# A graph network on one core: one-hots moved to ScalarE in two phases, 272 scatters moved between gathers, registers loaded once per four slots

## The chip, the cores and the metric

One core of one Trainium2 chip. The time is that of the device for one execution, in microseconds (us).

## The reference

100,000 nodes with 64 features, 50,000 edges sorted by `dst`. Four graph layers, each with a residual; `h` is the normalized, rectified `x`.

```python
edge_index = stack([src, dst])
h = maximum(layernorm(x), 0); x = x + L0(h, ..., src, dst)   # two SAGE layers:
#   h @ W_self + (segment_sum(h[src], dst) * deg_inv) @ W_neigh + b, relu, twice
h = maximum(layernorm(x), 0); x = x + L1(h, edge_index)      # segment_sum(h[src'], dst'), roles swapped
h = maximum(layernorm(x), 0); x = x + L2(h, edge_index, edge_type, weight, self_loop_w)
#   per relation r: segment_sum(where(type == r, h[src] @ weight[r], 0), dst), + h @ self_loop.T, relu
h = maximum(layernorm(x), 0); x = x + L3(h, edge_weight, edge_index)  # weighted segment_sum
```

## The kernel before

Nodes lie in blocks of 512 (128 partitions x `C` = 4), 196 of them; edges in columns of 128, `T` = 392 columns, in 49 groups of `G` = 8. The stages follow each other with a barrier between them, and within a stage each engine has its own program and semaphores; nothing is reordered by a scheduler.

`place_edges` sorts the edges by `dst` (a = 0) and by `src` (a = 1). TensorE and VectorE rank each column (`climb`, `rank`, `heat`); after a group VectorE writes its target rows (`row`, L399), and GpSimd sends the columns of both tables, `load[a]`, to DRAM with one indirect DMA each (L150), 784 scatters. Beside that the first dense layer of all nodes is computed (`dense0`). After the last group VectorE works out the plan of slots (`slots`), and SyncE reads both tables back into `edges[a]` (L135). `tab[0]` is used by phases A, B, D and E, `tab[1]` by C alone.

Phases A and B are the two SAGE layers, C the second graph layer, D the relations, E the last. In `phase` GpSimd gathers the rows of all 392 columns into `far` (L675) and adds to `landed` once a group. The other engines walk over slots, one per step; a slot is a block and a window of `K` = 3 columns. `steps` writes out for each engine which stage of which slot comes in which step: `(placing, 7)` is placing for the slot 7 ahead. It unrolls `U` = 4 steps. In each step:

- VectorE makes `spread` (L858: rows x one-hot of the column of the block), and in A, B and D the one-hot `place` of the partition (L849). In C and E it makes only `rel` (L842), and ScalarE makes `place` from it (`placing`: three Abs into `apart`, one Relu).
- TensorE sums them (`front`, `ps_sum`), VectorE adds that to the running `agg` (L918), and in A and B scales (`mean`, L935) and adds the own term (`whole_sum`, L943).
- A only: TensorE turns that (`turn`), ScalarE rectifies it (`evacuate`, `A_turned`), TensorE multiplies with the next layer's weights (`product`: L721 and L723, `A_ps_mix`), ScalarE takes it out (`activate`, `A_made`), and stores it.
- B only: VectorE makes `xn` (L954), ScalarE's queue stores it.

The first window that needs group r + 1 of the gathers is that of iteration r (slots 4r to 4r + 3); VectorE waits for it in `spreading`:

```python
                elif u == 0:
                    until(dve, edge_scaled if edge_norm else landed, r + 2)
```

Each `relate` and each `spreading` first loads the number of its first column into a register, with `chunk_of` (L837).

Of the kernel before, what the change touches and what calls it, by code (L numbers as in the profile page):

```python
# [5 lines left out]
N, D, E, REL = 100000, 64, 50000, 8  # L6
# [19 lines left out]
FREED = 1024  # L26
FAR = 1.0e6
# [4 lines left out]
assert NP == NG and NB * BLK % (128 * PC) == 0 and 128 * T >= E and SMAX + LEAD + U <= SROOM <= 128 * J and NBP <= 256  # L32
# [31 lines left out]
def place_edges(nc, io, keepers):  # L64

    with ExitStack() as ctx:
# [14 lines left out]
        load = [sb(f"load{a}", [128, T, PW[a]]) for a in range(2)]  # L81
# [9 lines left out]
        row = sb("row", [128, 2, T], i32)  # L91
# [30 lines left out]
        def _(sp):  # L122
# [14 lines left out]
            sp.wait_ge(edges_in, 32)  # L137

        @block.gpsimd
        def _(pool):  # L140
            nc.gpsimd.iota(iota_i[:, :], pattern=[[1, NBP]], base=0, channel_multiplier=0).then_inc(iota_made, 1)
            nc.gpsimd.iota(pidx_i[:, :], pattern=[[128, J]], base=0, channel_multiplier=1).then_inc(iota_made, 1)
            for g in range(NG):
                pool.wait_ge(rowed, g + 1)
                if g >= 4:
                    pool.wait_ge(sent[g % 4], (g // 4) * 16 * 2 * G)
                for c in range(G):
                    t = g * G + c
                    for a in range(2):
                        nc.gpsimd.indirect_dma_start(  # L150
                            out=io["tab"][a], out_offset=bass.IndirectOffsetOnAxis(ap=row[:, a, t:t + 1], axis=0),
                            in_=load[a][:, t, :], in_offset=None).then_inc(sent[g % 4], 16)
            for k in range(4):
                pool.wait_ge(sent[k], ((NG - 1 - k) // 4 + 1) * 16 * 2 * G)
            pool.sem_inc(scattered, 1)
# [127 lines left out]
        def _(dve):  # L283
# [96 lines left out]
            def ranks(g, final=False):  # L380
# [9 lines left out]
                for a in range(2):  # L390
# [8 lines left out]
                v.scalar_tensor_tensor(out=row[:, :, bass.ds(g * G, G)], in0=low_i[:, :, :], scalar=float(T), in1=high_i[:, :, :],  # L399
                                       op0=ALU.mult, op1=ALU.add).then_inc(rowed, 1)  # L400
# [89 lines left out]
def phase(nc, io, keepers, tag, a, rows_of, h_of, x_of, weights, bias, x_to, h_to,  # L490
          degrees=False, weighted=False, relational=False, sage=False, norm=True, edge_norm=False, chained=False):

    with ExitStack() as ctx:
# [9 lines left out]
        if chained:  # L503
# [3 lines left out]
        held = U if chained else 2  # L507
# [13 lines left out]
        if sage:  # L521
            whole_sum = sb(q("whole_sum"), [128, U, W])
# [35 lines left out]
        gathered, landed = S("gathered"), sem(q("landed"))  # L558
        if edge_norm:
# [36 lines left out]
        def steps(eng, stages):  # L596

            last = eng.value_load(iters[0:1, 0:1], min_val=NG, max_val=-(-SMAX // U))  # L600
            for n in range(-max(s[1] for s in stages), U):
                step(n, n % U, n // U, stages, True)
            counted = [s[1] for s in stages if len(s) > 2]
            begin = 1
            if counted:
                begin = (NPAIR - 1 - U - max(counted)) // U + 1
                with eng.Fori(1, begin) as i:  # L607
                    for u in range(U):
                        step(None, u, i, stages, True)
                for n in range(begin * U, NG * U):  # L610
                    step(n, n % U, n // U, stages, True)
                begin = NG
            with eng.Fori(begin, last) as i:
                for u in range(U):
                    step(None, u, i, stages, False)
# [36 lines left out]
        def _(sp):  # L652
            def fetch_block(t, dst, arrived, used, first_only=False):
                def stage(n, u, r):
# [8 lines left out]
                       *([(store(sp), 0)] if relational else [])])  # L663
            if relational:
# [7 lines left out]
        def _(pool):  # L672
            for g in range(NG):
# [4 lines left out]
                if g > 0:  # L678
                    pool.wait_ge(gathered[(g - 1) % U], ((g - 1) // U + 1) * 16 * G)
                    pool.sem_inc(landed, 1)  # L680
            pool.wait_ge(gathered[(NG - 1) % U], ((NG - 1) // U + 1) * 16 * G)
# [3 lines left out]
        def _(pe):  # L685
# [19 lines left out]
            def turn(n, u, r):  # L705
# [6 lines left out]
                t = hb if relational else whole_sum  # L712
# [42 lines left out]
        def _(act):  # L755
# [76 lines left out]
        def _(dve):  # L832
            v = nc.vector

            def chunk_of(n):

                return dve.value_load(ids[0:1, 2, bass.ds(n, 1)], min_val=0, max_val=T)  # L837

            def relate(n, u, r):
                c0 = chunk_of(n)  # L840
# [3 lines left out]
            def spreading(n, u, r):  # L844
                c0 = chunk_of(n)
                w, c = before(u, r, 2)
                until(dve, summed[w], c)
                if not chained:
# [80 lines left out]
            def average(n, u, r):  # L929
# [3 lines left out]
                w, c = before(u, r, 4)  # L933
                until(dve, whole[w], c)
                v.tensor_tensor(cd(mean[:, u, :]), agg[:, u, :, 0:D], wide(dinv[:, bass.ds(n, 1), :].rearrange("p a c -> p (a c)")), ALU.mult).then_inc(meaned[u], 1)  # L935

            def add_own(n, u, r):
# [3 lines left out]
                if bias:  # L941
                    until(dve, turn_made[u], r)
                v.tensor_tensor(whole_sum[:, u, :], mean[:, u, :], hb[:, u, :], ALU.add).then_inc(whole[u], 1)  # L943

            def mix(n, u, r):
# [6 lines left out]
                rest = whole_sum[:, u, :] if sage else agg[:, u, :, :].rearrange("p c d -> p (c d)")  # L952
# [49 lines left out]
            if chained:  # L1002
# [28 lines left out]
            if degrees:  # L1031
                steps(dve, [(add_up, 3), (add_own, 2), (clamp, 3), (spreading, 5), (invert, 3), (average, 3)])
            elif relational:
                steps(dve, [(kinds, 14, "pair"), (add_up, 3), (choose, 10, "pair"), (mix, 1), (spreading, 5)])
            elif norm:
                steps(dve, [(relate, 8), *early, (centre, 2), (variance, 1), (add_up, 3), *late, (total, 3), (reciprocal, 0), (spreading, 5), (last, 0)])
            elif sage:
                steps(dve, [(add_up, 3), (mix, 1), (spreading, 5), (average, 3), (add_own, 2)])
            else:
                steps(dve, [(relate, 8), *early, (add_up, 3), *late, (spreading, 5)])  # L1040
# [125 lines left out]
```

## Time and profile before

| | |
|---|---|
| median of 3 runs | 4982.26 us (4979.53 to 4984.9) |
| the profiled execution | 4981.34 us, span 4979.4 us |
| VectorE busy | 3885.6 us, 78% |
| TensorE busy | 3453.4 us, 69% |
| GpSimd busy | 3016.6 us, 61% |
| ScalarE busy | 1457.2 us, 29% |
| mean granted clock of TensorE | 0.89 of full speed |

The shares are averages over six stages. `place_edges` takes the span up to 1137 us, A up to 1935, B to 2655, C to 3495, D to 4342 and E the rest. In the rows PE is TensorE, DVE VectorE, ACT ScalarE, POOL GpSimd and SP SyncE; a q behind the name is the engine's queue. "issue" is idle time in which the engine waited for nothing that the profile shows. A row of a stretch gives its window and length, then busy us and (count) of PE, PEld (the weight loads), DVE, ACT and POOL, then the granted clock, the share of the DMA engines and GB/s. Line numbers are those of the kernel before.

### The profile page before, as it was taken

How to read it: one execution, taken by the hardware profiler on the slowest of the kernel's cores; microseconds unless marked ns; L12 is line 12 of the kernel's file. 1: busy time of each engine (PE TensorE's matmuls, PEld its weight loads, DVE VectorE, ACT ScalarE, POOL GpSimd, SP SyncE). 2: the span in 40 equal slices, each digit the busy share in tenths (PEclk: the TensorE clock that was granted, in tenths of full speed). 3: DMA queues.
4: the chain of work that ended last, by engine and by line, in shares of the span. 5: the costliest groups of instructions: out<-in, count | busy, mean ns of one | idle time of the engine just before them, and what ended most of it. 6: DMA issues, size and time to landing. Idle time of an engine off the chain costs nothing. (4 is left out here: it accounts for less than half of the span.)

```text
span 4979.4 us, 97838 instructions
## 1 busy us (share of the span) xinstructions
PE 3453.4 (69%) x16161; PEld 2468.7 (50%) x16161; DVE 3885.6 (78%) x9615; ACT 1457.2 (29%) x3623; POOL 3016.6 (61%) x2754
## 2 busy tenths in 40 slices
PE   4888888605888886555553666565799999556667
PEld 3444444303555554333332444444688888445455
DVE  6888888715777776888886888888688888567777
ACT  1222222101222221000002555555233333155555
POOL 2777777777777403888855777500777730077771
PEclk9777777658999998899997888989899999889999
DMA  1222222103444433555543444433344443334443
GB/s 40 91 89 90 90 91 90 65 2 100 132 131 131 120 108 97 140 141 141 140 133 85 125 125 127 118 101 108 88 127 128 128 115 103 98 91 117 114 116 105
DMA packets 536134, 533.24 MB, mean 107 GB/s; under 512 B 107762, under 2 KB 485618, under 8 KB 536052
## 3 DMA queue, kind: packets, MB, share of 16 engines
q1 hardware_dynamic: 255284, 252.16, 16.5%
q10 hardware_dynamic: 192960, 214.26, 12.4%
q0 software_dynamic: 87808, 66.01, 8.0%
q14 instruction: 64, 0.52, 0.0%
q8 instruction: 18, 0.29, 0.0%
HBM read 288.61 MB, written 243.43 MB: 107 GB/s over the span
## 5 line engine op out<-in xcount | busy, mean ns | idle before, releaser
L675 POOL DMA_INDIRECT far<-Y,edges x784 | 941.5, 1201 | 498.0 <-POOLq L47 259.7
L675 POOL DMA_INDIRECT far<-X,edges x784 | 844.0, 1076 | 622.7 <-POOLq L47 384.3
L675 POOL DMA_INDIRECT far<-H,edges x392 | 429.5, 1096 | 416.0 <-POOLq L47 296.8
L701 PE MATMUL B_ps_sum<-B_spread,B_place 128*128 128x256 f32 x1278 | 359.8, 422 | 360.7 <-DVE B_place L849 224.5
L150 POOL DMA_INDIRECT placed_dst<-load,row x392 | 399.9, 1020 | 189.6 <-issue 119.2
L701 PE MATMUL A_ps_sum<-A_spread,A_place 128*128 128x260 f32 x1278 | 333.3, 397 | 243.0 <-DVE A_spread L858 139.4
L701 PEld LDWEIGHTS B_ps_sum<-B_spread,B_place 128*128 128x128 f32 x1278 | 243.8, 205 | 476.7 <-DVE B_place L849 300.1
L150 POOL DMA_INDIRECT placed_src<-load,row x392 | 400.1, 1021 | 119.6 <-issue 119.6
L349 DVE SCALAR_TENSOR_TENSOR junk<-iota,blk,acc 128x208 f32<-128x208 f32 x784 | 332.4, 425 | 156.6 <-PE acc L211 134.2
L699 PE MATMUL C_ps_sum<-C_xb,ident 128*128 128x256 f32 x418 | 169.1, 492 | 342.0 <-DVE C_spread L858 227.9
L701 PEld LDWEIGHTS A_ps_sum<-A_spread,A_place 128*128 128x128 f32 x1278 | 226.9, 191 | 313.4 <-issue 231.8
L701 PE MATMUL C_ps_sum<-C_spread,C_place 128*128 128x256 f32 x1254 | 369.6, 440 | 0.0
L701 PE MATMUL E_ps_sum<-E_spread,E_place 128*128 128x256 f32 x1278 | 313.6, 382 | 0.0
L701 PE MATMUL D_ps_sum<-D_spread,D_place 128*128 128x256 f32 x1278 | 313.5, 382 | 0.0
L701 PEld LDWEIGHTS C_ps_sum<-C_spread,C_place 128*128 128x128 f32 x1254 | 285.8, 228 | 54.0
L191 PE MATMUL rows<-w_sage,turned 128*128 128x256 f32 x784 | 302.1, 522 | 0.0
L699 PE MATMUL E_ps_sum<-E_xb,ident 128*128 128x256 f32 x426 | 146.4, 425 | 222.3 <-DVE E_spread L858 125.6
L209 PE MATMUL acc<-block_hot,not_before 128*128 128x208 bf16 x782 | 230.3, 310 | 94.3 <-DVE junk L349 85.6
L811 ACT ACTIVATE A_made<-A_ps_mix 128x512 f32<-128x512 f32 x209 | 124.8, 597 | 579.4 <-PE A_ps_mix L723 579.4
L699 PEld LDWEIGHTS C_ps_sum<-C_xb,ident 128*128 128x128 f32 x418 | 79.4, 226 | 416.9 <-issue 411.9
L701 PEld LDWEIGHTS E_ps_sum<-E_spread,E_place 128*128 128x128 f32 x1278 | 245.0, 192 | 34.0
L759 ACT ACTIVATE E_apart<-iota,E_rel 128x128 f32<-128x128 f32 x645 | 211.8, 391 | 140.3 <-issue 74.9
(250 smaller groups left out, 8228.6 us busy)
## 6 DMA issues: line engine op xcount, KB each, us to landing
D_hb<-H SPq DMA_DIRECT2D x216, 128.0 KB
E_xb<-X SPq DMA_DIRECT2D x216, 128.0 KB
A_hb<-S SPq DMA_DIRECT2D x213, 128.0 KB
B_hb<-S SPq DMA_DIRECT2D x213, 128.0 KB
D_xb<-X SPq DMA_DIRECT2D x213, 128.0 KB
B_xb<-in_x SPq DMA_DIRECT2D x212, 128.0 KB
C_xb<-X SPq DMA_DIRECT2D x212, 128.0 KB
Y<-A_made ACTq DMA_DIRECT2D x208, 128.0 KB
```

Of the source, the lines that this page charges most:

```text
L150: nc.gpsimd.indirect_dma_start(out=io["tab"][a], out_offset=bass.IndirectOffsetOnAxis(ap=row[:, a, t:t + 1], axis=0), in_=load[a][:, t, :] ...
L191: mm = nc.tensor.matmul(out[:, k * 256:(k + 1) * 256], turned0[:, 2 * q + k, :], keepers["sage0"][:, :, :, :].rearrange("p c s d -> p (c s ...
L209: nc.tensor.matmul(acc[a][:, 0:NBP], not_before[:, :], hot[a][:, (c - 1) % G, :], start=False, stop=True, skip_group_check=True)
L349: v.scalar_tensor_tensor(out=junk[a][:, :], in0=iota[:, :], scalar=blk[a][:, bass.ds(t, 1)], in1=acc[a][:, 0:NBP], op0=ALU.is_equal, op1=A ...
L675: nc.gpsimd.indirect_dma_start(out=far[:, c, 0:D], out_offset=None, in_=io[rows_of][0:NB * BLK, :], in_offset=bass.IndirectOffsetOnAxis(ap ...
L699: nc.tensor.matmul(p[:, 0:W], ident[:, :], xb[:, u, :], start=True, stop=False)
L701: mm = nc.tensor.matmul(p[:, 0:sums], place[:, u % held, k, :], spread[:, u % 2, k, :, :].rearrange("p c d -> p (c d)"), start=(k == 0 and ...
L759: d = nc.scalar.activation(apart[:, u % 2, k, :], iota[:, 0:128], ACT.Abs, bias=rel[:, u, k:k + 1])
L811: nc.scalar.activation(made[:, u, :, :].rearrange("p s (c d) -> p c s d", d=D), ps_mix[u % 2][:, :].rearrange("p (c s d) -> p c s d", s=2, ...
```

## The change

- `place_edges`: GpSimd sends in each group the 8 scatters of table 0, and of table 1 only 2 or 3 (`EARLY`, 120 in all). `row` is written by two instructions, the rows of table 1 into a tensor that stays. The columns of table 1 are loaded from `edges[1]` itself. Only `edges[0]` is read back.
- A and B: after each group of 8 gathers GpSimd sends 2 or 3 more scatters of table 1 (136 in each phase, `LATE`). `edges[1]` is read back at the end of B.
- A and B: `place` is made by ScalarE as in C and E; VectorE makes `rel`. The buffer `whole_sum` is gone, the own term is added into `mean`.
- All phases: VectorE loads the column numbers for four steps with one instruction (`load_chunks`; four registers in D, seven elsewhere, since `relate` runs ahead). The order of VectorE's stages is changed so that `spreading` comes last.

```diff
+EARLY = [g * 120 // NG for g in range(NG + 1)]
+LATE = {"A": [EARLY[NG] + g * 136 // NG for g in range(NG + 1)], "B": [EARLY[NG] + 136 + g * 136 // NG for g in range(NG + 1)]}
...
-                for c in range(G):
-                    t = g * G + c
-                    for a in range(2):
+                for a, columns in ((0, range(g * G, g * G + G)), (1, range(EARLY[g], EARLY[g + 1]))):
+                    for t in columns:
                         nc.gpsimd.indirect_dma_start(
...
-            for a in range(2):
-                sp.dma_start(edges[a][:, 0:T, :].rearrange("p t w -> p (t w)"),
-                             io["tab"][a].rearrange("(p t) w -> p (t w)", t=T)).then_inc(edges_in, 16)
+            sp.dma_start(edges[0][:, 0:T, :].rearrange("p t w -> p (t w)"), io["tab"][0].rearrange("(p t) w -> p (t w)", t=T)).then_inc(edges_in, 16)
...
-        if chained:
+        by_act = chained or sage
+        if by_act:
             rel, apart = sb(q("rel"), [128, U, K]), sb(q("apart"), [128, 2, K, 128])
...
+            if tag == "B":
+                for k in range(U):
+                    sp.wait_ge(scattered[k], 16 * sum(LATE[tag][g + 1] - LATE[tag][g] for g in range(k, NG, U)))
+                sp.dma_start(keepers["edges"][1][:, 0:T, :].rearrange("p t w -> p (t w)"), io["tab"][1].rearrange("(p t) w -> p (t w)", t=T)).then_inc(edges_in, 16)
...
                     pool.sem_inc(landed, 1)
+                if tag in LATE:
+                    until(pool, scattered[g % U], 16 * sum(LATE[tag][b + 1] - LATE[tag][b] for b in range(g % U, g, U)))
+                    for t in range(LATE[tag][g], LATE[tag][g + 1]):
+                        nc.gpsimd.indirect_dma_start(
+                            out=io["tab"][1], out_offset=bass.IndirectOffsetOnAxis(ap=keepers["src_row"][:, t:t + 1], axis=0),
+                            in_=keepers["edges"][1][:, t, :], in_offset=None).then_inc(scattered[g % U], 16)
...
             elif bias:
-                steps(act, [(activate, 1), (evacuate, 2), (store(act), 0)])
+                steps(act, [(activate, 1), (placing, 7), (evacuate, 2), (store(act), 0)])
             elif sage:
-                steps(act, [(store(act), 0)])
+                steps(act, [(placing, 7), (store(act), 0)])
...
-            def chunk_of(n):
-
-                return dve.value_load(ids[0:1, 2, bass.ds(n, 1)], min_val=0, max_val=T)
+            def load_chunks(n):
+
+                skip = max(0, -5 - n) if isinstance(n, int) else 0
+                wanted = chunk_registers[skip:]
+                chunks[:] = [None] * len(chunk_registers)
+                if wanted:
+                    dve.load(wanted, ids[0:1, 2, bass.ds(n + 5 + skip, len(wanted))])
+                    chunks[skip:] = [dve.snap(reg, min_val=0, max_val=T) for reg in wanted]
...
-                steps(dve, [(add_up, 3), (add_own, 2), (clamp, 3), (spreading, 5), (invert, 3), (average, 3)])
+                steps(dve, [(relate, 8), (add_up, 3), (clamp, 3), (add_own, 2), (invert, 3), (average, 3), (spreading, 5)], load_chunks)
...
-                steps(dve, [(relate, 8), *early, (centre, 2), (variance, 1), (add_up, 3), *late, (total, 3), (reciprocal, 0), (spreading, 5), (last, 0)])
+                steps(dve, [(relate, 8), *early, (centre, 2), (variance, 1), (add_up, 3), *late, (total, 3), (reciprocal, 0), (last, 0), (spreading, 5)], load_chunks)
...
-                steps(dve, [(add_up, 3), (mix, 1), (spreading, 5), (average, 3), (add_own, 2)])
+                steps(dve, [(relate, 8), (add_up, 3), (mix, 1), (average, 3), (add_own, 2), (spreading, 5)], load_chunks)
```

ScalarE in the loop of A, one step and the start of the next. `A_made` is `activate`, `A_turned` is `evacuate`, and DMA the stores. Before:

```order
L811 ACTIVATE A_made<-A_ps_mix 128x4x2x64
L805 ACTIVATE A_turned<-A_ps_turn 128x256
L631 ISA
L631 TENSOR_LOAD ids
L631 ISA x2
L635 ISA
L635 DMA Y<-A_made 128x256
L635 DMA S<-A_made 128x256
L811 ACTIVATE A_made<-A_ps_mix 128x4x2x64
```

Of the change (`A_apart` and `A_place` are `placing`):

```order
L830 ACTIVATE A_made<-A_ps_mix 128x4x2x64
L63 REGISTER_ALU
L778 ACTIVATE A_apart<-iota,A_rel 128x128 x3
L63 ISA
L783 ACTIVATE A_place<-A_apart 128x384
L824 ACTIVATE A_turned<-A_ps_turn 128x256
L636 ISA
L636 TENSOR_LOAD ids
L636 ISA x2
L640 ISA
L640 DMA Y<-A_made 128x256
L640 DMA S<-A_made 128x256
```

The four instructions of placing now stand between `A_made` and `A_turned` of the same step.

GpSimd in phase A. Before, all gathers in one row:

```order
L671 UNCONDITIONAL_BRANCH
L675 DMA far<-Y,edges 128x64 x392
L493 UNCONDITIONAL_BRANCH
```

Of the change:

```order
L681 UNCONDITIONAL_BRANCH
L685 DMA far<-Y,edges 128x64 x8
L694 DMA placed_src<-edges,src_row 50176x3 x2
L685 DMA far<-Y,edges 128x64 x8
L694 DMA placed_src<-edges,src_row 50176x3 x3
L685 DMA far<-Y,edges 128x64 x8
```

Two or three scatters stand behind each eight gathers; B is the same.

## Rows read from the trace of the kernel before

**Rows 1.** Stretches in phases A, B, C, D and E: busy time by engine

```profile
1180.00:1680.00 500.00, 431.64 (x1783) 288.60 (x1781) 389.47 (x960) 119.61 (x275) 390.90 (x359) 1.00 0.46 131
1980.00:2560.00 580.00, 301.00 (x1065) 203.62 (x1066) 511.22 (x1066) 0.00 (x0) 472.12 (x355) 0.94 0.52 141
2720.00:3190.00 470.00, 289.42 (x974) 214.55 (x972) 421.30 (x823) 249.09 (x671) 367.27 (x338) 0.87 0.45 126
...
3560.00:4040.00 480.00, 445.96 (x3040) 400.03 (x3039) 413.54 (x885) 165.14 (x508) 374.25 (x348) 1.00 0.46 127
4400.00:4870.00 470.00, 325.21 (x1318) 236.33 (x1316) 372.27 (x699) 277.26 (x741) 366.20 (x341) 1.00 0.42 116
```

**Rows 2.** VectorE's lines in those stretches: count, busy, mean ns, idle before

```profile
L849 DVE SCALAR_TENSOR_TENSOR A_place<-edges,base,A_behind 128x384 f32<-128x384 f32 x137 | 84.7, 618 | 97.6 <-issue 97.6
...
L849 DVE SCALAR_TENSOR_TENSOR B_place<-edges,base,B_behind 128x384 f32<-128x384 f32 x177 | 109.4, 618 | 68.8 <-issue 68.8
...
L858 DVE TENSOR_TENSOR C_spread<-far,C_hot 128x768 f32 x122 | 115.4, 946 | 26.8 <-issue 26.8
L842 DVE TENSOR_SCALAR C_rel<-edges,base 128x3 f32 x122 | 29.7, 243 | 12.6 <-issue 8.9
...
L896 DVE TENSOR_TENSOR D_by_kind<-far,D_kind 128x512 f32 (+1 forms) x127 | 89.6, 706 | 56.1 <-PE D_ps_kind L734 55.9 <-issue 0.2
...
L918 DVE SCALAR_TENSOR_TENSOR E_agg<-E_agg,keep,E_ps_sum 128x256 f32<-128x256 f32 x164 | 78.4, 478 | 32.0 <-DMA out_x<-E_agg 26.1 <-issue 0.7
```

**Rows 3.** Line 399: ns min/median/max, first and last start

```profile
L399 DVE SCALAR_TENSOR_TENSOR row<-low_i,high_i x49: 174/175/178, 89.3 to 941.7; 128x16 int32 x47, 128x16 int32<-128x16 int32 x2
```

**Rows 4.** Timeline at the end of `place_edges`: start, us, engine, line, operation

```profile
1023.27 0.70 DVE L475 COPY base<-rows 128x544 f32<-128x544 f32 x1
...
1127.63 0.96 POOL L150 DMA_INDIRECT placed_src<-load,row  x1 [0.30 <-issue]
...
1130.21 0.42 SPq L135 DMA_DIRECT2D edges<-placed_src  x1
...
1137.78 1.26 POOL L675 DMA_INDIRECT far<-Y,edges  x1 [9.19 <-POOLq L47]
```

**Rows 5.** Timeline of GpSimd: the first gather of B, and of C

```profile
1935.46 2.35 POOL L675 DMA_INDIRECT far<-Y,edges  x1 [250.48 <-POOLq L47]
...
2654.63 2.30 POOL L675 DMA_INDIRECT far<-X,edges  x1 [86.60 <-POOLq L47]
```

**Rows 6.** Tile `A_made`: the stores of phase A

```profile
L635 ACTq DMA_DIRECT2D Y<-A_made x208: 343/344/356, 1177.7 to 1931.2; - x104
```

**Rows 7.** Timeline of one step of A: TensorE and ScalarE

```profile
1411.68 0.39 PE L721 MATMUL A_ps_mix<-b,ones 3*128 3x512 bf16 x1
1412.00 1.13 PE L723 MATMUL A_ps_mix<-w_sage,A_turned 128*128 128x256 f32 x4
...
1413.26 0.60 ACT L811 ACTIVATE A_made<-A_ps_mix 128x512 f32<-128x512 f32 x1 [3.08 <-PE A_ps_mix L723]
...
1413.75 0.38 ACT L805 ACTIVATE A_turned<-A_ps_turn 128x256 f32<-128x256 f32 x1
```

**Rows 8.** Timeline of ScalarE in C: one slot's placing

```profile
3307.59 0.97 ACT L759 ACTIVATE C_apart<-iota,C_rel 128x128 f32<-128x128 f32 x3
3308.59 0.52 ACT L764 ACTIVATE C_place<-C_apart 128x384 f32<-128x384 f32 x1
```

**Rows 9.** Timeline of one step of B: VectorE and GpSimd

```profile
2299.84 0.95 DVE L858 TENSOR_TENSOR B_spread<-far,B_hot 128x768 f32 x1
2300.05 1.55 POOL L675 DMA_INDIRECT far<-Y,edges  x1 [0.30 <-issue]
2300.70 0.42 DVE L935 TENSOR_TENSOR B_mean<-B_agg,dinv 128x256 f32<-128x256 f32 x1
...
2301.77 0.42 DVE L954 SCALAR_TENSOR_TENSOR B_xn<-B_whole_sum,B_xb 128x256 f32<-128x256 f32 x1
2301.91 1.09 POOL L675 DMA_INDIRECT far<-Y,edges  x1 [0.30 <-issue]
```

More of the change, by code:

```diff
@@ L80, in place_edges @@
         blk = [sb(f"blk{a}", [128, T]) for a in range(2)]
-        load = [sb(f"load{a}", [128, T, PW[a]]) for a in range(2)]
+        load, row = [sb("load0", [128, T, PW[0]]), keepers["edges"][1][:, 0:T, :]], [sb("row0", [128, T], i32), keepers["src_row"]]
         lo, hi = sb("lo", [128, 2, T], bf16), sb("hi", [128, 2, T], bf16)
@@ L398, in ranks @@
                 dve.wait_ge(row_steps, g * 5 + 5)
-                v.scalar_tensor_tensor(out=row[:, :, bass.ds(g * G, G)], in0=low_i[:, :, :], scalar=float(T), in1=high_i[:, :, :],
-                                       op0=ALU.mult, op1=ALU.add).then_inc(rowed, 1)
+                for a in range(2):
+                    made = v.scalar_tensor_tensor(out=row[a][:, bass.ds(g * G, G)], in0=low_i[:, a, :], scalar=float(T), in1=high_i[:, a, :],
+                                                  op0=ALU.mult, op1=ALU.add)
+                made.then_inc(rowed, 1)
             def slots(a):
@@ L506, in phase @@
             behind = sb(q("behind"), [128, 128])
-        held = U if chained else 2
+        held = U if by_act else 2
         place = sb(q("place"), [128, held, K, 128])
@@ L594, in step, with steps, round_of @@
                     stage(r + (u + ahead) // U)
-        def steps(eng, stages):
+        def steps(eng, stages, begin_round=None):
+            def round_of(n, i, more):
+                for u in range(U):
+                    m = None if n is None else n + u
+                    if begin_round and u == 0:
+                        begin_round(i * U if n is None else n)
+                    step(m, u, i, stages, more)
             last = eng.value_load(iters[0:1, 0:1], min_val=NG, max_val=-(-SMAX // U))
-            for n in range(-max(s[1] for s in stages), U):
-                step(n, n % U, n // U, stages, True)
+            for n in range(-max(s[1] for s in stages) // U * U, U, U):
+                round_of(n, n // U, True)
             counted = [s[1] for s in stages if len(s) > 2]
@@ L711, in turn @@
                 until(pe, turn_out[v], c)
-                t = hb if relational else whole_sum
+                t = hb if relational else mean
                 for j in range(2):
@@ L932, in average @@
                 until(dve, added[u], r + 1)
-                w, c = before(u, r, 4)
-                until(dve, whole[w], c)
+                until(dve, turn_made[u] if bias else mixed[u], r)
                 v.tensor_tensor(cd(mean[:, u, :]), agg[:, u, :, 0:D], wide(dinv[:, bass.ds(n, 1), :].rearrange("p a c -> p (a c)")), ALU.mult).then_inc(meaned[u], 1)
@@ L940, in add_own @@
                 until(dve, own_in[u], (r + 1) * 16)
-                if bias:
-                    until(dve, turn_made[u], r)
-                v.tensor_tensor(whole_sum[:, u, :], mean[:, u, :], hb[:, u, :], ALU.add).then_inc(whole[u], 1)
+                v.tensor_tensor(mean[:, u, :], mean[:, u, :], hb[:, u, :], ALU.add).then_inc(whole[u], 1)
             def mix(n, u, r):
```

47 lines of the change are left out of this document (26 added, 21 removed).

## The prediction

> **What bounds the kernel now.** I read the stretches first, then VectorE's lines in each of them, then the timeline at the seams between the stages and of single steps. The program is six stages behind each other: `place_edges`, then the phases A, B, C, D and E; each ends in a barrier, so the stages' times add up.
>
> In the stretches [rows 1] VectorE is the busiest engine in B, C and E (88, 90 and 79%), TensorE in D (446.0 of 480 us) and by its modelled ends in A (431.6 of 500, VectorE 389.5). But in A, as in B, VectorE has nearly no other idle time than one that its own queue makes, and that makes it the bound there: the idle time ahead of the one-hots `A_place` and `B_place`, 0.71 and 0.39 us a step, is put down to "issue" [rows 2], the register load of `chunk_of`. The same lines give the length of a step (one slot of the phase): A 500/137 = 3.65 us, B 580/177 = 3.28, C 470/122 = 3.85, E 470/164 = 2.87. TensorE's clock is at its upper level of 2.4 GHz throughout in A, D and E (1.00), and at 1.2 GHz for part of B (0.94) and C (0.87) [rows 1].
>
> `place_edges` is bound by GpSimd: the last `row` of the sort is made at 941.7 us [rows 3] and VectorE's last copy ends at 1023.97, but the last scatter starts only at 1127.6, and the first gather of A waits for it and for the load of `edges` until 1137.8 [rows 4]. In A and B GpSimd only issues gathers. C's first gather starts at 2654.6, 86.6 us after the end of B's last [rows 5]: 25 steps of 3.28 and some 5 us, because the first spread that needs the last group of gathers stands 25 steps before the end.
>
> **The change, part by part.**
>
> *place_edges.* 272 of 784 scatters leave. Per group of 8 columns 8 + 120/49 = 10.45 remain; at 1.26 us (0.96 and 0.30 of issue [rows 4]) that is 13.2 us, less than the 17.8 us that VectorE takes for a group ((941.7 - 89.3)/48, its `row` from the first to the last [rows 3]). So GpSimd no longer sets the end: its last group goes out some 15 us after the last `row`, and the load of the one table is hidden beside the 82 us of `slots`. The end is VectorE's 1024.0 [rows 4] plus the extra `row` instruction in each of 49 groups (0.1 us each, 5 us) plus the seam: 7.6 us lie between the load's issue at 1130.2 and the first gather now, the load included; without it I take 2. 1137.8 - 1031 = 107; I take -105 us. Bounds: -112 (nothing for the extra instruction and the seam) to -90.
>
> *A, GpSimd.* 136 scatters are added to 392 gathers, 2.78 per group. Gathers go out every 500/359 = 1.39 us [rows 1]. 528 issues at that spacing are 735 us, inside A's 797.7 (1935.46 - 1137.78 [rows 4, 5]) but no longer with 250 us to spare.
>
> *A, VectorE.* Busy 389.5/137 = 2.84 us a step [rows 1, 2]. `place` (0.618) goes, `rel` (0.243) comes; instructions overlap by about 0.08 each, so 2.84 - 0.54 + 0.16 = 2.46, and with the loop's end and one load of seven registers in four steps about 2.6. VectorE is then no bound.
>
> *A, ScalarE: the step on which the sum rests.* Its order becomes `activate`(n+1), `placing`(n+7), `evacuate`(n+2), stores. TensorE's `product`(n+2) waits for `evacuate`(n+2); `activate`(n+2) waits for that product; and `placing` stands between the two on ScalarE. Nothing in this circle runs beside another part of it: product 1.45 us (from the bias' start at 1411.68 to the end of `w_sage` at 1413.13), 0.13 to `A_made`, 0.60, then placing, then 0.38 for `A_turned` [rows 7], then about 0.11 to TensorE (an estimate, by the 0.13 the other way). Placing takes 1.52 us in C where it waits for nothing (3307.59 to 3308.59 + 0.52 [rows 8]). With 0.08 of overlap twice: 1.45 + 0.13 + 0.60 + 1.52 + 0.38 + 0.11 - 0.16 = 4.03 us a step against 3.65 now. Before, the circle without placing is 2.6 and hidden under VectorE's 3.65. A has 208 steps [rows 6]; 797.7 less 208 x 3.65 leaves 38.5 us at its ends. After: 208 x 4.03 + 38.5 = 877, +79 us. A group of gathers and scatters (10.78 x 1.39 = 15.0 us) fits into four steps (16.1), so the added scatters are free here. Bounds for A: -38 (no circle, see the first rival) to +115 (with a lower clock).
>
> *B.* No dense product, no circle. VectorE: 511.2/177 = 2.89 busy, less 0.54 plus 0.16 = 2.5, about 2.62 with the loop's end. GpSimd now has 10.78 issues a group. A gather is held up while VectorE runs an operation with two operands in SBUF: the gather that starts at 2300.05 inside `B_spread` takes 1.55 us, the one that starts at 2301.91 in `B_xn` 1.09, against 0.96 for a scatter with no neighbour [rows 9]. That locks two gathers to one step: 580/355 = 1.634 us each [rows 1], half of 3.28. With a step of 2.62 two gathers still fit (2 x 1.26 = 2.52), so eight take four steps, 10.5 us, and 2.78 scatters at 1.26 add 3.5 in which VectorE waits for `landed`. 14.0 x 49 = 686, plus 25 x 2.62 and 5: 756 against 719.2 (2654.63 - 1935.46 [rows 5]): +36 us. VectorE's gain is given away to GpSimd. Bounds: 528 x 1.26 + 70 = 735 (+16) to 528 x 1.634 + 70 = 933 (+214); I take a value near the lower end, since `place`, one of the operations that hold a gather up, leaves VectorE. The second table's load (less than the 7.6 us above) stands in SyncE's queue behind its last fetches, five steps ahead of the end, and is hidden.
>
> In the rows only one of the two is held up: the gather that starts at 2300.05 waits for the end of `B_spread`, but `B_mean` starts at 2300.70, before that gather's end at 2301.60 [rows 9]. The Trainium skill, "SBUF — State Buffer", section "SBUF: two separate sides", says more: an operation of VectorE with two SBUF inputs and a GpSimd operation that reads SBUF lock one port pair, and the second is blocked for the whole of the first, whichever came first. The rows agree for VectorE coming first, and disagree for GpSimd coming first; what this would cost is in rival 2.
>
> *C, D, E.* Two register loads a step give way to one load in four. C is idle 48.7/122 = 0.40 us a step, 26.8 us of the stretch ahead of `C_spread` for "issue". But `last` now stands right behind the `reciprocal` it needs. Bounds 0 and -83 (0.40 x 208); I take -22. E: idle 97.7/164 = 0.60 a step, of which 0.20 waits for the store of `E_agg`, and two gathers (470/341 = 1.38 each) already fill 2.76 of the 2.87 us. Bounds 0 to -70; I take -18. D is TensorE's; VectorE waits 56.1 us for it: -5, bounds 0 to -15.
>
> **Sum:** -105 + 79 + 36 - 22 - 5 - 18 = -35, against the profiled execution's own 4981.3 (span 4979.4): 4946 us. The median of the runs is 4982.3, so both give nearly the same. Less than 0.2% (10 us) can't be told from no change.
>
> **Rivals.**
> 1. *A's circle doesn't bind* (ScalarE's parts overlap more than I see). Then A is paced as B: 14.0 x 49 + 70 = 756, -42 instead of +79: 4825 us. For it: nothing in the rows; against: the order of the four parts. 0.05.
> 2. *Slower: gathers and scatters are held up in B.* Between 1.26 and 1.634 us each: at 1.40 B takes 528 x 1.40 + 70 = 809, 4999 us; at 1.634 933 us, 5123. Where VectorE too is held for a whole gather, a step is 2.62 + 2 x 0.96 = 4.54 and B 208 x 4.54 + 42 = 986, 5176. It turns the sign once an issue averages over 1.36 us (B at 790). For it: spread, `mean`, the sum and `xn` stand in one row and all hold gathers up; against: VectorE rests while it waits. and `B_mean` was not held. 0.15 for the middle, 0.05 for the end, 0.02 for the last.
> 3. *The register loads were worth more*: C -60, E -42, D -10: 4879. For it: the idle time is there; against: E's store and gathers, C's new neighbours. 0.10.
> 4. *TensorE's clock falls in A* because it idles in each circle (busy 3.15 of 4.03 us). At B's 0.94 the product stretches by 12%, 0.17 us a step, +36: 4982. 0.07.
>
> **How the numbers follow.** Forecast 0.56, its own range 4920 to 4975. Range of all: rival 1, both ends of 2 and a part of 3 are left out: 4885 to 5012. Faster: the forecast nearly whole, rivals 1 and 3: 0.72. Same: 0.09. Slower: rival 2 and part of the forecast's upper tail: 0.19.
>
> **What would show it.** A's first gather near 1031 us; in A `A_made` every 4.0 us with ScalarE's idle time ahead of `A_made` put down to the product, about 1.6 us a step; GpSimd idle at A's end for 100 us or more; in B VectorE waiting for `landed` ahead of `B_spread` in most groups, some 3 us each, and C's first gather about 756 us after B's. The prediction is wrong if A's step is under 3.7 us or B's issues average over 1.4 us.

## The result and the profile after

| | before | after |
|---|---|---|
| median of the runs, us | 4983.6 | 5216.4 |
| profiled execution, span, us | 4979.4 | 5214.1 |

The changed kernel is slower: the ratio is 1.0469, with a 95% interval of 1.0452 to 1.0485. The forecast was 4946 us.

The stages' lengths show where the time went. Each is read from the start of its first gather to the start of the next stage's first gather, on GpSimd's timeline; E ends with the span. In the kernel after:

```profile
1034.25 0.97 POOL L685 DMA_INDIRECT far<-Y,edges  x1 [69.09 <-POOLq L49]
...
1906.59 2.29 POOL L685 DMA_INDIRECT far<-Y,edges  x1 [176.18 <-POOLq L49]
...
2779.17 2.29 POOL L685 DMA_INDIRECT far<-X,edges  x1 [81.53 <-POOLq L49]
...
3633.36 2.36 POOL L685 DMA_INDIRECT far<-H,edges  x1 [250.08 <-POOLq L49]
...
4473.02 2.30 POOL L685 DMA_INDIRECT far<-X,edges  x1 [119.56 <-POOLq L49]
```

| us | place_edges | A | B | C | D | E |
|---|---|---|---|---|---|---|
| before | 1137.8 | 797.7 | 719.2 | 840.7 | 846.4 | 637.7 |
| after | 1034.3 | 872.3 | 872.6 | 854.2 | 839.7 | 741.1 |
| moved by | -103.5 | +74.6 | +153.4 | +13.5 | -6.7 | +103.3 |
| forecast | -105 | +79 | +36 | -22 | -5 | -18 |

place_edges, A and D came out within 5 us; B, C and E missed by 117, 36 and 121 us, all upwards.

The stretches that answer to [rows 1], in the order A, B, C, D, E, with the same columns:

```profile
1080.00:1700.00 620.00, 467.01 (x2037) 325.78 (x2035) 410.21 (x1096) 354.93 (x942) 477.05 (x470) 1.00 0.44 118
1960.00:2680.00 720.00, 397.46 (x1056) 278.14 (x1056) 439.01 (x1056) 265.51 (x704) 574.70 (x477) 0.71 0.40 113
2830.00:3360.00 530.00, 312.76 (x1081) 227.53 (x1080) 458.24 (x911) 275.52 (x742) 426.68 (x340) 0.89 0.43 121
3700.00:4340.00 640.00, 601.19 (x4095) 539.52 (x4095) 545.67 (x1193) 222.29 (x680) 536.11 (x341) 1.00 0.43 122
4530.00:5000.00 470.00, 327.18 (x1105) 240.98 (x1104) 295.40 (x590) 232.98 (x621) 367.28 (x338) 0.83 0.37 100
```

In B only GpSimd is nearly full: VectorE fell from 88% of the stretch to 61%, and GpSimd's 477 issues in 720 us are one every 1.51 us, of which 0.30 us each is the idle time for "issue". In E VectorE fell from 79% to 63% and nothing took its place: every engine waits, and TensorE's granted clock, 1.00 before, is 0.83, so part of the stretch ran at 1.2 GHz.

**E.** VectorE's lines of the kernel after in that stretch (count, busy time, mean ns, idle time before them), for the last of [rows 2]:

```profile
L945 DVE SCALAR_TENSOR_TENSOR E_agg<-E_agg,keep,E_ps_sum 128x256 f32<-128x256 f32 x139 | 66.2, 476 | 104.0 <-PE E_ps_sum L720 52.7 <-DMA out_x<-E_agg 51.2
L869 DVE TENSOR_SCALAR E_rel<-edges,base 128x3 f32 x138 | 32.3, 234 | 56.5 <-issue 56.5
```

The only loads in front of `E_rel` are those of the seven registers at L863, 34 in this stretch (min/median/max in ns):

```profile
L863 DVEq TENSOR_LOAD <-ids x34: 1620/1634/1860, 4539.2 to 4991.0; - x34
```

So 56.5/34 = 1.66 us of idle time per round of four steps is the load, with nothing beside it. One round's timeline shows what the late `E_rel` does next:

```profile
4703.99 0.69 PE L718 MATMUL E_ps_sum<-E_xb,ident 128*128 128x256 f32 x2 [1.87 <-DVE E_spread L885]
...
4704.52 1.46 PE L720 MATMUL E_ps_sum<-E_spread,E_place 128*128 128x256 f32 x6
...
4705.38 0.23 DVE L869 TENSOR_SCALAR E_rel<-edges,base 128x3 f32 x1 [1.58 <-issue]
4705.64 0.98 ACT L778 ACTIVATE E_apart<-iota,E_rel 128x128 f32<-128x128 f32 x3 [1.66 <-DVE E_rel L869]
...
4707.38 0.95 DVE L885 TENSOR_TENSOR E_spread<-far,E_hot 128x768 f32 x1
...
4708.67 1.02 PE L718 MATMUL E_ps_sum<-E_xb,ident 128*128 128x256 f32 x2 [2.69 <-DVE E_spread L885]
...
4709.49 2.76 PE L720 MATMUL E_ps_sum<-E_spread,E_place 128*128 128x256 f32 x6
```

Everything that stands behind the load on VectorE's queue is late, `E_spread` too; TensorE idles 2.69 us for it and then takes 2.76 us for six products that took 1.46 us at 4704.52, before that wait: nearly twice as long, as at the lower of the clock's two levels. Then `E_agg` waits for TensorE. A step is 470/139 = 3.38 us, against 2.87.

**B.** GpSimd's two lines and VectorE's wait for them, in B's stretch:

```profile
L685 POOL DMA_INDIRECT far<-Y,edges x354 | 443.3, 1252 | 107.9 <-issue 107.9
L694 POOL DMA_INDIRECT placed_src<-edges,src_row x123 | 131.5, 1069 | 37.5 <-issue 36.9 <-DMA far<-Y,edges 0.6
```

```profile
L885 DVE TENSOR_TENSOR B_spread<-far,B_hot 128x768 f32 x176 | 168.0, 954 | 173.7 <-POOLq L690 167.2 <-issue 6.5
...
L869 DVE TENSOR_SCALAR B_rel<-edges,base 128x3 f32 x176 | 39.2, 223 | 69.0 <-issue 69.0
```

The 528 issues run from 1906.6 to 2697.7 us, 1.498 us each, and VectorE waits 167.2 us for them (44 groups, 3.8 us each).

### The profile page after: what moved, and what is told of

Its sections match the earlier page's. It is cut to its first block and busy times, and to the rows that moved or that the text cites. A ratio compares the mean times of both kernels' runs of the same rounds, so it can differ in the third digit from the quotient of the medians.

```text
span 5214.1 us, 95295 instructions
## 1 busy us (share of the span) xinstructions
PE 3591.6 (69%) x16161; PEld 2592.8 (50%) x16161; DVE 3703.5 (71%) x9668; ACT 2081.8 (40%) x5343; POOL 3202.6 (61%) x2754
## 5 line engine op out<-in xcount | busy, mean ns | idle before, releaser
L685 POOL DMA_INDIRECT far<-X,edges x784 | 910.7, 1162 | 439.4 <-issue 228.3
L685 POOL DMA_INDIRECT far<-Y,edges x784 | 881.5, 1124 | 483.6 <-POOLq L49 245.3
L685 POOL DMA_INDIRECT far<-H,edges x392 | 601.0, 1533 | 369.2 <-POOLq L49 250.1
L720 PE MATMUL B_ps_sum<-B_spread,B_place 128*128 128x256 f32 x1278 | 468.8, 530 | 403.2 <-issue 283.1
L720 PEld LDWEIGHTS B_ps_sum<-B_spread,B_place 128*128 128x128 f32 x1278 | 328.2, 270 | 543.8 <-issue 482.9
L720 PE MATMUL E_ps_sum<-E_spread,E_place 128*128 128x256 f32 x1278 | 377.5, 440 | 0.0
L778 ACT ACTIVATE B_apart<-iota,B_rel 128x128 f32<-128x128 f32 x645 | 211.9, 391 | 410.1 <-DVE B_rel L869 333.0
L885 DVE TENSOR_TENSOR B_spread<-far,B_hot 128x768 f32 x213 | 203.3, 954 | 211.0 <-POOLq L690 194.0
L694 POOL DMA_INDIRECT placed_src<-edges,src_row x272 | 284.4, 1046 | 83.0 <-issue 72.0
L824 ACT ACTIVATE D_turned<-D_ps_turn 128x256 f32<-128x256 f32 x214 | 82.2, 384 | 538.4 <-PE D_ps_turn L733 538.4
```

Source lines behind the costliest of these rows:

```text
L685: nc.gpsimd.indirect_dma_start(out=far[:, c, 0:D], out_offset=None, in_=io[rows_of][0:NB * BLK, :], in_offset=bass.IndirectOffsetOnAxis(ap ...
L694: nc.gpsimd.indirect_dma_start(out=io["tab"][1], out_offset=bass.IndirectOffsetOnAxis(ap=keepers["src_row"][:, t:t + 1], axis=0), in_=keep ...
L720: mm = nc.tensor.matmul(p[:, 0:sums], place[:, u % held, k, :], spread[:, u % 2, k, :, :].rearrange("p c d -> p (c d)"), start=(k == 0 and ...
L778: d = nc.scalar.activation(apart[:, u % 2, k, :], iota[:, 0:128], ACT.Abs, bias=rel[:, u, k:k + 1])
L824: nc.scalar.activation(turned[:, u % 2, :, :], ps_turn[u % len(ps_turn)][:, :, :], ACT.Copy if relational else ACT.Relu).then_inc(turn_out ...
L885: v.tensor_tensor(spread[:, u % 2, :, :, :], rows, picks, ALU.mult).then_inc(spread_made[u], 1)
```

## The experiments

All ratios are to the kernel before, with 95% intervals. The stages of each profiled execution, read as above:

| us | place_edges | A | B | C | D | E | span |
|---|---|---|---|---|---|---|---|
| before | 1137.8 | 797.7 | 719.2 | 840.7 | 846.4 | 637.7 | 4979.4 |
| after | 1034.3 | 872.3 | 872.6 | 854.2 | 839.7 | 741.1 | 5214.1 |
| e1 one load per use, rest as after | 1032.6 | 868.6 | 848.6 | 891.6 | 844.8 | 628.2 | 5114.4 |
| e2 before, loads per round | 1131.6 | 700.4 | 705.4 | 847.5 | 839.2 | 737.2 | 4961.3 |
| e3 after, evacuate first | 1034.0 | 807.2 | 875.9 | 855.2 | 839.1 | 737.7 | 5149.0 |
| e4 before, scatters moved | 1029.4 | 833.8 | 866.4 | 840.8 | 845.6 | 641.2 | 5057.1 |
| e5 after, scatters back | 1145.6 | 862.6 | 705.6 | 857.9 | 838.6 | 735.4 | 5145.6 |
| e6 e2 with the load split | 1136.5 | 698.8 | 705.0 | 842.1 | 838.5 | 708.9 | 4929.8 |
| e9 e2 with one register a slot in C, E | 1139.6 | 698.8 | 702.1 | 841.2 | 838.6 | 635.5 | 4855.7 |
| e10 e9 with scatters in A's tail | 1025.0 | 722.4 | 708.4 | 840.9 | 838.9 | 631.2 | 4766.7 |
| e11 e10 with B's mean on ScalarE | 1030.9 | 703.6 | 688.7 | 834.4 | 838.3 | 630.5 | 4726.3 |

**e1: loads back.** `chunk_of` in `relate` and `spreading`, as before the change.

In `relate` (`spreading` has the same edit):

```diff
-                c0 = chunks[U - 1 + u]
+                c0 = chunk_of(n)
```

> The changed kernel with one register loaded per slot again, in each of the two places, as before the change; the scatters between gathers and ScalarE's one-hots stay. Load theory (the load of 7 registers at a round's start, 1.62 us in the trace after, stands bare on VectorE's queue once per four slots, and the burst behind it lets TensorE's clock fall): E goes back from 741 to 638 to 650 us, C from 854 to 835 to 845, B loses the 69 us that B_rel waited for the load and perhaps some of its low clock (872 to 780 to 810), A stays at 872 since ScalarE's circle binds it; in all 5216 to about 5020 (4990 to 5060). Order theory (it is the reordering on VectorE and the one-hots' new homes that cost, not the load): E, C and the whole stay within 20 us of 5216.

Measured 5116.8 us, ratio 1.0264 (1.0240 to 1.0288). E is back at 628: the load theory has the direction, and E fell 10 us below its range. B gained only 24 us, and C got longer by 37, so the sum missed the expected range by 57 us. In C e1 differs from e4 (below) in one thing alone, `last` ahead of `spreading`, and C takes 891.6 us against 840.8. VectorE now waits for its own `reciprocal` ahead of `last`, whose output is `C_hn`; in e4 it has no idle time there. C of e1, 2830 to 3360 us:

```profile
L1008 DVE SCALAR_TENSOR_TENSOR C_hn<-C_xc,C_st 128x512 f32<-128x512 f32 x64 | 44.6, 697 | 16.7 <-DVE C_st L999 16.7
```

**e2: loads alone.** The kernel before with `load_chunks` in all phases, 4 registers in A, B and D, 7 in C and E.

> The kernel before with the registers loaded once per four slots and nothing else of the change. Load theory: E 638 to about 741 us and C 841 to about 850 to 860, as in the whole change (7 registers, 1.6 us bare per round); A, B and D with 4 registers (0.96 us in the trace after of D) move by less than 15 us each; in all 4982 to 5070 to 5110. Forecast's theory (loads are a gain: 0.31 us saved for each left out): 4920 to 4940.

Measured 4963.2 us, ratio 0.9947 (0.9928 to 0.9967): neither range. E costs its +99.5 and C +7, but A gains 97 us that no theory had. VectorE's lines in A, 1200 to 1700 us, against [rows 2]:

```profile
L860 DVE SCALAR_TENSOR_TENSOR A_place<-edges,base,A_behind 128x384 f32<-128x384 f32 x157 | 96.0, 611 | 0.0
L929 DVE SCALAR_TENSOR_TENSOR A_agg<-A_agg,keep,A_ps_sum 128x260 f32<-128x260 f32 x157 | 75.3, 479 | 62.4 <-issue 62.4
```

The 0.71 us a step ahead of `A_place` are gone; 0.40 stand ahead of `A_agg`, behind a load of four registers every fourth step. A step falls from 3.65 to 500/157 = 3.18 us.

**e3: evacuate first in A.** One edit to the changed kernel.

```diff
-                steps(act, [(activate, 1), (placing, 7), (evacuate, 2), (store(act), 0)])
+                steps(act, [(activate, 1), (evacuate, 2), (placing, 7), (store(act), 0)])
```

> The changed kernel with ScalarE's evacuation ahead of the one-hots in A, so that the product that waits for it is not held for the placing. Circle theory (A's 75 us are ScalarE's placing inside the circle activate, placing, evacuate, product): A falls from 872 to 790 to 830 us, bound then by 3.8 gathers and scatters per step at 1.32 us or by VectorE; the whole 5216 to 5135 to 5175. Queue theory (GpSimd's issues bind A: 528 issues at 1.318 us are the 696 us to the last issue): A stays within 15 us, the whole within 15 us of 5216.

Measured 5151.6 us, ratio 1.0325 (1.0300 to 1.0351). A falls by 65 us to 807: the circle was the bound. Its gathers and scatters now end 699 us after its start, and it ends 108 us behind them. What bounds A then is not settled: between 1100 and 1660 us VectorE waits 78 us ahead of `A_rel`, where the load stands, 64 us for TensorE ahead of `A_agg`, and 3 us for GpSimd.

**e4: scatters alone.** The kernel before with the scatters of the change.

> The kernel before with only the scatters moved: 136 between A's gathers, 136 between B's; loads and one-hots stay as before. place_edges falls by about 103 us. Spacing theory (in B a gather or scatter takes 1.50 us from issue to issue because VectorE's operations hold the descriptors back, whoever makes the one-hots): B's 528 issues take 528 x 1.5 = 791 us and B grows by 100 to 150 us, A by 0 to 10 us; the whole 4982 to 4980 to 5040. Burst theory (the wide spacing in B came from the loads and ScalarE's one-hots; without them it is 1.30 us, 528 x 1.30 = 686 us): B grows by 0 to 40 us, the whole is 4880 to 4920.

Measured 5060.4 us, ratio 1.0149 (1.0126 to 1.0172). B grows by 147 us with loads and one-hots as before, at the top of the spacing theory's range for B; A grows by 36, more than expected, and place_edges falls by 108. The whole is 20 us above that theory's range. GpSimd in B, 1900 to 2600 us:

```profile
L684 POOL DMA_INDIRECT far<-Y,edges x351 | 431.0, 1228 | 107.0 <-issue 107.0
L693 POOL DMA_INDIRECT placed_src<-edges,src_row x122 | 125.6, 1030 | 37.2 <-issue 33.5 <-DMA far<-Y,edges 3.7
```

A scatter adds its own 1.03 + 0.30 = 1.33 us to the queue, 136 of them 181 us; the gathers give 36 back by being shorter (1.31 to 1.22 us over the whole phase).

**e5: scatters back.** The changed kernel with `EARLY` up to `T` and no `LATE`.

> The changed kernel with all 392 scatters of the source sort sent in place_edges again, none between gathers; the loads and ScalarE's one-hots stay. Moving the scatters alone gave place_edges -108, A +36 and B +147 us. Circle theory: A stays at 860 to 875 us, since ScalarE's circle binds it whatever GpSimd does; B falls from 873 to 700 to 730 us; place_edges goes back up by 103; C, D and E stay; in all 5216 + 103 - 150 = 5160 to 5180. Rival (ScalarE's one-hots cost B as well as A): B stays over 800 us and the whole over 5250.

Measured 5152.3 us, ratio 1.0344 (1.0322 to 1.0365); A, B and the later stages as the circle theory has them, the whole 8 us under its range. B is at 705.6 with its one-hots on ScalarE, and at 705.4 in e2 with them on VectorE: with the loads made per round, their move gives B nothing. (With single loads, from e4 to e1, B fell by 18 us with the one-hots and the order.) GpSimd in B, 2100 to 2600 us, and four rows of the timeline:

```profile
L683 POOL DMA_INDIRECT far<-Y,edges x311 | 405.9, 1305 | 94.9 <-issue 91.8 <-DMA far<-Y,edges 3.0
```

```profile
2305.71 0.41 DVE L959 TENSOR_TENSOR B_mean<-B_agg,dinv 128x256 f32<-128x256 f32 x1
...
2306.04 0.41 DVE L965 TENSOR_TENSOR B_mean<-B_mean,B_hb 128x256 f32<-128x256 f32 x1
2306.06 2.08 POOL L683 DMA_INDIRECT far<-Y,edges  x1 [0.30 <-issue]
2306.38 0.95 DVE L883 TENSOR_TENSOR B_spread<-far,B_hot 128x768 f32 x1
```

The gather that starts at 2306.06 lasts 2.08 us: it ends 0.81 us after `B_spread` does, as if it could only begin when that ended. The traces, gather by gather, show where the long ones come from. In the kernel before, all of the gathers that start between 1980 and 2560 us start while a `B_spread` or a `B_xn` runs, and end 0.81 to 0.83 us after that operation; the longest takes 1.60 us. In e5, 94 of 310 start with none of VectorE's operations on two SBUF tiles running, and take 0.94 to 0.95 us each; but 66 take over 1.9 us, and all of these start in the first `B_mean` of a slot. So with `B_place` gone VectorE's other operations stand closer together, and a gather waits through several of them. The minimum, median and maximum in ns, before and in e5:

```profile
L675 POOL DMA_INDIRECT far<-Y,edges x355: 1084/1346/1596, 1979.8 to 2558.5; - x178
```

```profile
L683 POOL DMA_INDIRECT far<-Y,edges x311: 940/1097/2100, 2099.3 to 2598.8; - x156
```

**e6: the load in two.** In e2, 5 registers at a round's start and 2 at its third slot, in C and E.

> The kernel before with the registers loaded per round, but in C and E as two loads, 5 registers at a round's start and 2 at its third slot, in place of one of 7 (1.62 us; by 0.31 us for one and 0.96 us for four, 0.22 us a register, the two take 1.2 and 0.5 us, 1.7 in all). Exposed-time theory (E's 99 us of the run with the loads alone are the whole load time standing bare, plus TensorE's slower clock behind it): E stays at 725 to 745 us. Rest theory (it is the length of the one rest that lets the clock fall, and the shorter rests are hidden by work already queued): E falls to 640 to 700 us at a granted clock near 1.00, the whole from 4963 to 4865 to 4925.

Measured 4929.7 us, ratio 0.9890 (0.9869 to 0.9910): between the two. E falls by 28 of its 99 us, and its granted clock is no higher. E, 4290 to 4740 us, of e2, e6 and e9 in this order:

```profile
4290.00:4740.00 450.00, 315.01 (x1060) 232.96 (x1061) 281.52 (x562) 223.93 (x597) 353.49 (x317) 0.82 0.38 101
```

```profile
4290.00:4740.00 450.00, 337.34 (x1087) 246.81 (x1088) 288.11 (x577) 228.61 (x610) 350.32 (x328) 0.79 0.39 103
```

```profile
4290.00:4740.00 450.00, 334.69 (x1264) 249.94 (x1263) 337.58 (x670) 264.77 (x707) 350.53 (x327) 0.91 0.44 115
```

So the part of the rest theory on the clock falls (0.79 with E shorter), and the part on hiding stands in its direction: the idle time ahead of `E_rel` goes from 53.4 us for 132 steps to 37.6 for 136. The clock and E's length do not move together in these three runs, and e9 (below) has E as short as before at 0.91. The slow products above show that the lower clock costs something after a wait; how much of E's loss it is was not separated.

**e7, e9: one register a slot.** In C and E `relate` loads it, `spreading` uses it three slots later, and there is no load per round there. Against e2, in `relate`:

```diff
-                c0 = chunks[U - 1 + u]
+                dve.load([chunk_registers[(u - 1) % U]], ids[0:1, 2, bass.ds(n, 1)])
+                c0 = chunks[(u - 1) % U] = dve.snap(chunk_registers[(u - 1) % U], min_val=0, max_val=T)
```

> The kernel before with 4 registers loaded per round in A, B and D, and in C and E one register per slot, loaded for the relations and kept for the spreading three slots later (4 loads of 0.31 us per round there, where before there were 8). Load theory: A 700, B 705, D 840 us as in the run with the loads alone; E back from 737 to 620 to 640 us at clock 1.00, C from 848 to 820 to 842; in all 4963 to 4840 to 4870. Rival (E's loss came from the reordered prologue of the rounds, not from the 7-register load): E stays over 700 us and the whole over 4930.

In e7 (and in e8) `spreading` of C and E took stale columns for three of four slots; e7 took 4864.2 us, ratio 0.9759 (0.9737 to 0.9781), inside the load theory's range. e9 reads the register anew in `spreading`:

```diff
-                c0 = chunks[(u - 1) % U]
+                c0 = dve.snap(chunk_registers[(u - 1) % U], min_val=0, max_val=T) if chained else chunks[(u - 1) % U]
```

> The kernel before with 4 registers loaded per round in A, B and D, and in C and E one register per slot, loaded for the relations and read again by the spreading three slots later. In the run e7_load_ring the spreading of C and E read a copy of that register made in an earlier round, and so summed wrong chunks; here it copies the register where it uses it. Load theory: as e7_load_ring with a register move more per slot: A 700, B 703, C 842, D 839, E 640 to 650 us, in all 4860 to 4880. Rival (the stale offsets made C and E quicker than right ones are): C and E together 20 us or more over that, the whole over 4885.

e9 measured 4850.2 us, ratio 0.9733 (0.9717 to 0.9750), 10 us under the load theory's range. E is 635 us, 102 under e2, and `E_rel` hardly waits any more (idle time 4.8 us for 158 of them). The stale columns had not made e7 quicker.

**e8, e10: scatters where GpSimd rests.** 280 in place_edges, 112 behind A's last gather.

```diff
+EARLY = [g * 280 // NG for g in range(NG + 1)]
+LATE = {"A": [EARLY[NG]] * NG + [T]}
```

> The kernel of the one-register ring, with 280 of the source sort's scatters sent in place_edges and the other 112 behind A's last gather, where GpSimd has nothing to do for the last 148 us of A (112 scatters x 1.33 us = 149 us). Queue theory (a scatter costs its 1.33 us only where GpSimd's queue is what a stage waits for): place_edges -103 us, A and B within 10 us of the ring's; in all the ring's time less 95 to 105, so 4740 to 4775 if that is 4840 to 4870. Rival (scatters disturb A wherever they are, through their writes or through VectorE): A +30 us or more, the whole over 4780.

e8, with e7's stale columns: 4780.1 us, ratio 0.9591 (0.9571 to 0.9610). A is 23 us longer than in e7, which neither theory has, and the whole falls between them, at the rival's lower end.

> The kernel e9_ring with 280 of the source sort's scatters in place_edges and 112 behind A's last gather: e8_tail_scatters with the register read where it is used. Queue theory: place_edges -103 us, A +22, B +8, as there; in all 4775 to 4795. Rival: as for e9_ring, over 4805.

e10 measured 4768.5 us, ratio 0.9574 (0.9558 to 0.9590), 7 us under the range. Against e9, place_edges falls by 115 us and A grows by 24: the 112 scatters are sent in 156.8 us, 1.40 us each in the mean, and end 13 us before B's first gather, a little too late to be free.

```profile
1577.95 1.00 POOL L695 DMA_INDIRECT placed_src<-edges,src_row  x1 [3.85 <-DMA far<-Y,edges]
...
1733.76 0.96 POOL L695 DMA_INDIRECT placed_src<-edges,src_row  x1 [0.30 <-issue]
...
1747.36 2.32 POOL L685 DMA_INDIRECT far<-Y,edges  x1 [12.64 <-POOLq L49]
```

**e11: B's mean on ScalarE.** Also 296 scatters early and 96 late.

```diff
+                for c in range(C):
+                    half = nc.scalar.activation(mean[:, u, c * D:(c + 1) * D], agg[:, u, c, 0:D], ACT.Copy, scale=dinv[:, bass.ds(n, 1), c])
```

> The kernel e10_ring_tail with two edits: in B ScalarE multiplies the sums by the inverse degrees (B_mean, 0.42 us a slot on VectorE, now two activations), and 296 scatters go out in place_edges and 96 behind A's last gather. Hold theory (in B a gather waits for VectorE's operations on two tiles of SBUF, 1.31 us in the mean against 0.95 alone, and B is bound by its 392 gathers): with one of five such operations gone the mean falls to 1.18 to 1.26 us and B from 711 to 670 to 700 us; the other edit moves A by -10 to -22 and place_edges by 0 to +12 us; in all 4725 to 4765. Rival (the gathers' time depends on DMA traffic, not on VectorE): B stays over 705 us and the whole over 4770.

Measured 4713.2 us, ratio 0.9461 (0.9445 to 0.9476), 12 us under the expected range. The profiled execution, from which the stages are read, took 4728.2 us, inside it; C is 6 us shorter there, which no edit explains. ScalarE needs four activations a slot, not two. B falls by 20 us. GpSimd in B of e10 and of e11:

```profile
L685 POOL DMA_INDIRECT far<-Y,edges x310 | 406.7, 1312 | 94.5 <-issue 90.8 <-DMA far<-Y,edges 3.7
```

```profile
L685 POOL DMA_INDIRECT far<-Y,edges x324 | 411.9, 1271 | 99.0 <-issue 95.0 <-DMA far<-Y,edges 4.0
```

The gathers are 0.04 us shorter in these stretches, 392 x 0.04 = 16 of the 20 us; less than the hold theory's 0.05 to 0.13, but in its direction. B at 689 us is inside that theory's range and rules the rival out (over 705 us).

## Why the prediction was wrong, step by step

The miss of 270 us splits by the stages: B 117, E 121, C 36, the rest within 5 each. The runs split the change itself, each part put on the one before it (e4, then e1, then after). No edit from e4 to e1 touches E, so its -13 there is how far a stage can move by itself:

| us | place_edges | A | B | C | D | E | sum |
|---|---|---|---|---|---|---|---|
| scatters moved (e4) | -108 | +36 | +147 | 0 | -1 | +4 | +78 |
| ScalarE's one-hots and VectorE's order (e1) | +3 | +35 | -18 | +51 | -1 | -13 | +57 |
| loads per round (after) | +2 | +4 | +24 | -37 | -5 | +113 | +100 |

*place_edges: right.* GpSimd no longer sets its end: VectorE's last copy ends at 1032.55 us and the first gather starts at 1034.25. Forecast -105, measured -103.5.

```profile
1031.85 0.70 DVE L477 COPY base<-rows 128x544 f32<-128x544 f32 x1
```

*A's circle: right in mechanism, and near in size.* `A_made` comes every 3.93 us (4.03 forecast), with ScalarE idle for the product ahead of it 266.1/157 = 1.69 us a step:

```profile
1400.89 0.60 ACT L830 ACTIVATE A_made<-A_ps_mix 128x512 f32<-128x512 f32 x1 [1.63 <-PE A_ps_mix L742]
...
1401.38 0.97 ACT L778 ACTIVATE A_apart<-iota,A_rel 128x128 f32<-128x128 f32 x3
1402.39 0.52 ACT L783 ACTIVATE A_place<-A_apart 128x384 f32<-128x384 f32 x1
1402.82 0.36 ACT L824 ACTIVATE A_turned<-A_ps_turn 128x256 f32<-128x256 f32 x1
...
1404.82 0.60 ACT L830 ACTIVATE A_made<-A_ps_mix 128x512 f32<-128x512 f32 x1 [1.63 <-PE A_ps_mix L742]
```

Undoing it (e3) returns 65 us. That the total missed by only 4 us is in part luck: the step was 0.10 us too long in the forecast, 21 us in 208 steps, and A's ends took 872.3 - 208 x 3.93 = 55 us in place of 38.5. What the sum did not see is that the loads alone take 97 us off A (e2), all of it swallowed by the circle; and that the added scatters, put at nothing, cost 36 us without the circle (e4) and 10 us under it (after against e5).

*B: the failed step.* It took 1.26 us for an issue where 1.498 was measured, on the ground that `place`, one of the operations that hold a gather up, leaves VectorE. e5 shows that its leaving changes the gathers from 1.31 us to 1.29 in the mean of the phase, and B not at all beyond what the loads alone give. Rival 2 had the mechanism and the point at which the sign turns, 1.36 us: at the measured 1.498 its formula gives 528 x 1.498 + 70 = 861, and B took 872.6. Its chance was put too low. The step also took B in the kernel before to be VectorE's, from the idle time ahead of `B_place`; but GpSimd's queue was just as full there (392 x 1.614 + 86.6 = 719). Both engines went in one pace: in the stretch of [rows 1] VectorE never waited for GpSimd, and GpSimd never rested for more than 0.31 us. e2 shows how little room there was: the 0.39 us a step ahead of `B_place` went, 81 us in 208 steps, and B fell by 14 only, with VectorE now waiting for the gathers (1900 to 2400 us of e2):

```profile
L869 DVE TENSOR_TENSOR B_spread<-far,B_hot 128x768 f32 x156 | 148.1, 950 | 38.9 <-POOLq L683 38.9
```

On a queue that binds, every scatter costs its full 1.33 to 1.36 us (e4, after).

The prediction weighed what the Trainium skill, "SBUF — State Buffer", section "SBUF: two separate sides", says: that a GpSimd operation reading SBUF is blocked while VectorE runs an operation with two SBUF inputs, and the other way round when GpSimd is first. The trace of e5 agrees with the first half (2.08 us through the sum and the spread). The row from which the prediction read the second half does not show it, as `B_spread` still ran when `B_mean` started at 2300.70. e5 does: of its 94 gathers that nothing held, 40 have such an operation start inside their time, and neither becomes longer. One of them:

```profile
2325.37 0.95 POOL L683 DMA_INDIRECT far<-Y,edges  x1 [0.30 <-issue]
2326.10 0.96 DVE L883 TENSOR_TENSOR B_spread<-far,B_hot 128x768 f32 x1 [3.11 <-POOLq L688]
```

So VectorE was not blocked to the gather's end, and the measurement disagrees with the second half.

*C and E: the failed term is the load, and in C the order too.* The load was priced by what it removes, the idle time for "issue" of the single loads; the new load had no term in C and E. It takes 1.63 us for seven registers and stands in front of `rel`, on which ScalarE's one-hots and TensorE's sums hang; once a round all of them run dry. Per step of E: `E_agg` waits 104.0/139 = 0.75 us against 32.0/164 = 0.20 [rows 2]. The rest of VectorE's idle time, 0.40 before, is 0.51, of which the bare load is 0.41: it takes back all that the single loads had cost. Its busy time falls from 2.27 to 2.13. Together 0.55 + 0.11 - 0.14 = 0.52, and 208 steps of that are 108 us (measured +103.3). So the loss is not only the load's length but what it makes late, TensorE's slower products behind each wait included. In C the two meet: +51 us for `last` standing ahead of `spreading` (e1 against e4), which the prediction named but gave no price, and -37 for the loads on top of that order. In the old order the loads cost C 7 us (e2), where -22 was forecast.

*D: right* (-6.7), though its gathers went from 1.10 to 1.53 us in the mean; D is TensorE's and does not notice. They stretch in every run with the loads per round (1.52 to 1.53 us) and in none with single loads (1.09 to 1.10); by what way stays open.

*Rivals.* 1 (no circle in A) fell by e3; 3 (loads worth more in C, E and D) fell by e2 in C and E (+7 and +99), and the large gain was in A, where it had none; 4 (the clock falls in A) fell: 1.00. The clock fell in B (0.71) and E (0.83), where no rival had it.

## What to carry to other kernels

Before work is put on a queue, ask whether that queue is what the stage waits for: here the same scatters of some 1.3 us cost their full time between B's gathers, and 112 of them cost 24 us in the tail of A, where GpSimd had rested for 148 us (e10, 1.7% faster than e9 and 4.3% faster than before). Price a batched load by what stands behind it on its queue, not by the loads that it replaces: seven registers at once cost E 99 us, and one kept for two uses cost nothing. A gain that lands under another engine's bound is lost until that bound goes.

## What the runs showed of the hardware

A register load on VectorE's queue grows with its registers, and it differs by stage: 0.31 us for one (median of 1489 in the kernel before), 0.97 for four in D of the kernel after and 1.14 in A of e2, 1.63 for seven in B and E of the kernel after and 2.07 in A. The row of four, in A of e2:

```profile
L847 DVEq TENSOR_LOAD <-ids x39: 962/1141/1229, 1203.8 to 1687.6; - x39
```

A gather on GpSimd took 0.94 us when no VectorE operation on two SBUF tiles ran at its start; started inside one, it ended 0.81 to 0.83 us after that operation (kernel before, B).

TensorE's granted clock stayed at 1.00 in the dense A and D. In E, with the loads made per round, it fell from 1.00 to 0.83 (after), 0.82 (e2) and 0.79 (e6); in e9, with one register a slot, it was 0.91.
